# Attention with ALiBi and a spline feed-forward block: negated maxima taken from the bias instruction, and the batches written out

**Profiler page.** One profiled execution on the slowest core, in us unless ns is written; L12 is line 12 of the kernel. 1 busy time (PEld: TensorE's weight loads), 2 busy tenths in 40 slices (PEclk: granted clock), 3 DMA queues, 4 the chain that ended last, 5 costly groups with the idle time before them and its releaser, 6 DMA issues. The chain is left out here.

```text
span 876.1 us, 15410 instructions
## 1 busy us (share of the span) xinstructions
PE 712.3 (81%) x4884; PEld 562.1 (64%) x4884; DVE 547.9 (63%) x1337; ACT 429.0 (49%) x961; POOL 349.7 (40%) x207
## 2 busy tenths in 40 slices
PE   5668878877788887798798778138896999999997
PEld 4556666665566665576576656026775888888886
DVE  5287879979779977969979884547532221321312
ACT  4257566657547756656856662124543233233331
POOL 2344434434334433435434441417314223524534
PEclk9878889999889998899999679657999999999999
DMA  7982374345375326365525941947435546524401
GB/s 243 216 191 38 86 149 117 44 79 88 85 192 74 48 50 118 77 170 73 74 51 119 232 171 64 328 130 241 112 117 166 164 130 214 168 73 132 144 1 49
DMA packets 53031, 109.90 MB, mean 125 GB/s; under 512 B 6360, under 2 KB 6616, under 8 KB 51416
## 3 DMA queue, kind: packets, MB, share of 16 engines
q1 hardware_dynamic: 52808, 108.82, 49.6%
q10 hardware_dynamic: 144, 0.07, 0.0%
HBM read 59.32 MB, written 25.17 MB: 96 GB/s over the span
## 5 line engine op out<-in xcount | busy, mean ns | idle before, releaser
L995 POOL TENSOR_TENSOR work<-work 128x1280 f16<-128x1280 f32 x64 | 168.1, 2626 | 263.1 <-DVE work L720 263.1
L908 ACT ACTIVATE work<-work,neg_max 128x128 f32<-128x128 f32 (+3 forms) x256 | 140.7, 551 | 183.6 <-DVE neg_max L713 183.6
L528 PE MATMUL bank<-ident,work 128*128 128x128 f16 x1280 | 115.1, 236 | 61.2 <-DVE work L727 56.6
L707 DVE CUSTOM_DVE_ANT_0 work<-bank,dist 128x128 f32<-128x128 f32 (+3 forms) x256 | 116.7, 488 | 67.3 <-PE bank L514 65.8
L1483 POOL TENSOR_TENSOR in_lo<-inner,in_hi 128x512 fp32r<-128x512 f32 x64 | 84.1, 1315 | 179.1 <-ACT in_hi L1386 179.1
L528 PEld LDWEIGHTS bank<-ident,work 128*128 128x128 f16 x1280 | 81.4, 106 | 108.4 <-DVE work L727 74.4
L1437 DVE TENSOR_TENSOR inner<-bank,silu 128x512 f32<-128x512 f32 x64 | 44.1, 689 | 134.3 <-ACT silu L1380 122.3
L1386 ACT CAST in_hi<-inner 128x512 fp32r<-128x512 f32 x64 | 39.7, 621 | 146.5 <-PE bank L1325 137.5
L917 ACT COPY work<-bank 128x768 f16<-128x768 f16 (+1 forms) x128 | 107.8, 891 | 2.8 <-PE bank L528 2.8
L514 PE MATMUL bank<-k_stack,q_stack 96*128 96x256 f32 (+2 forms) x256 | 80.8, 393 | 27.1 <-issue 9.4
L1323 PE MATMUL bank<-w_room,in_hi 128*128 128x512 f32 x256 | 100.4, 392 | 0.5 <-POOL in_lo L1483 0.5
(11 more groups left out here) (102 smaller groups left out, 1426.0 us busy)
## 6 DMA issues: line engine op xcount, KB each, us to landing
q_stack<-parts SPq DMA_DIRECT2D x48, 256.0 KB, 5.6
k_stack<-parts SPq DMA_DIRECT2D x48, 256.0 KB, 5.6
z<-xt_scratch SPq DMA_DIRECT2D x128, 88.0 KB
x_in<-x SPq DMA_DIRECT2D x32, 256.0 KB, 4.6
xt_scratch<-xt_room SPq DMA_DIRECT2D x8, 1024.0 KB, 6.5
xt_room<-xt_scratch SPq DMA_DIRECT2D x6, 1024.0 KB, 8.1
factor<-c_basis SPq DMA_DIRECT2D x5, 1024.0 KB, 10.9
taps<-windows SPq DMA_DIRECT2D x5, 1024.0 KB, 12.9
```

What stands on the lines that cost most here:

```text
L528: mm = pe.transpose(pt_bank[i % 2][:, (part * n + k) * P:(part * n + k + 1) * P], probs16[:, s % 2, part, OFF[i] + k * P:OFF[i] + (k + 1) ...
L707: dve.tensor_tensor_reduce(probs[:, s % 2, OFF[i]:OFF[i] + n], score_bank[i % 2][:, 0:n], dist[:, S - n:S], 1.0, -3.4e38, ALU.add, ALU.max ...
L908: e = act.activation(tile, tile, ACT.Exp, bias=neg_max[:, s % 2, i:i + 1], scale=slope(s), accum_out=row_sum[:, s % 4, i:i + 1])
L995: pool.tensor_tensor(probs16[:, s % 2, 1, :], probs[:, s % 2, :], probs16[:, s % 2, 0, :], ALU.subtract).then_inc(lo_ready, 1)
```

**Old kernel.**

| quantity | value |
|---|---|
| median of three runs | 878.96 us (874.43 to 881.38) |
| the profiled execution's own time | 878.33 us |
| its span in the trace | 876.1 us |
| busy over the span | TensorE 712.3, VectorE 547.9, ScalarE 429.0, GpSimd 349.7 us |
| busy between 88 and 432 us (344 us) | TensorE 284.4, VectorE 292.3, ScalarE 217.3, GpSimd 146.9 us |
| granted TensorE clock, 88 to 200, 200 to 316, 316 to 432 us | 0.92, 0.93, 0.94 |
| granted TensorE clock, 600 to 876 us | 0.98 |
| instructions counted | 15410 |

**Reference program.**

```python
xn = layernorm(x)
q, k, v = xn @ Wq + bq, xn @ Wk + bk, xn @ Wv + bv          # 16 heads of 32
scores = einsum('bhqd,bhkd->bhqk', q, k) / sqrt(32)
scores += slope[h] * (key - (s - 1))                         # ALiBi
scores = where(causal, scores, finfo.min)
attn = softmax(scores)                                       # exp(scores - max) / sum
x + einsum('bhqk,bhkd->bhqd', attn, v) @ Wo + bo + down(silu(gate(xn)) * up(xn))
```

**Change tried.** The instruction that adds the distances now multiplies the sum by minus the slope and keeps the row minimum, which is the negated maximum as it stands. The tile that it leaves is thus scaled and negated, and the exponential takes it with the scale -1. The separate multiplication is gone. ScalarE waits for each tile's minimum, where it waited for the four negated maxima together. On all five engines the register loop over batches 1 to 3 becomes a Python loop, so that the instructions of the batches are written out.

```diff
-        row_max = sb("row_max", [P, 2, QT], F32)
...
-            with pe.Fori(1, B) as b:
+            for b in range(1, B):
...
                     dve.tensor_tensor_reduce(
                         probs[:, s % 2, OFF[i]:OFF[i] + n], score_bank[i % 2][:, 0:n], dist[:, S - n:S],
-                        1.0, -3.4e38, ALU.add, ALU.max, row_max[:, s % 2, i:i + 1]).then_inc(t_done, 1)
-
-            def negate_max(b, s):
-                dve.wait_ge(t_done, 64 * b + 4 * s + 4)
-                dve.tensor_scalar(neg_max[:, s % 2, :], row_max[:, s % 2, :], -slope(s), None,
-                                  ALU.mult).then_inc(nm_ready, 1)
+                        -slope(s), 3.4e38, ALU.add, ALU.min, neg_max[:, s % 2, i:i + 1]).then_inc(t_done, 1)
...
                     bias_and_max(b, s, (2, 3))
-                    negate_max(b, s)
...
             def exponentials(b, s):
-                act.wait_ge(nm_ready, H * b + s + 1)
                 if later(b) or s >= 4:
                     act.wait_ge(av_read, H * b + s - 3)
                 for i in range(QT):
+                    act.wait_ge(t_done, 64 * b + 4 * s + i + 1)
                     tile = probs[:, s % 2, OFF[i]:OFF[i] + (i + 1) * P]
                     e = act.activation(tile, tile, ACT.Exp, bias=neg_max[:, s % 2, i:i + 1],
-                                       scale=slope(s), accum_out=row_sum[:, s % 4, i:i + 1])
+                                       scale=-1.0, accum_out=row_sum[:, s % 4, i:i + 1])
```

More of the change, by code:

```diff
@@ L439, in attention @@
          pj_full, ln_stats, ln_mv, ln_var, rstd_ready, xn_ready, xh_ready,
-         full_ready, ql_ready, v_rest, v_mid, vh_ready, v_done, s_full, t_done, nm_ready, p_ready, hi_ready,
+         full_ready, ql_ready, v_rest, v_mid, vh_ready, v_done, s_full, t_done, p_ready, hi_ready,
          lo_ready, pt_full, av_full, av_read, ctx_ready, ch_ready) = sems(
@@ L443, in attention @@
             "ln_var", "rstd_ready", "xn_ready", "xh_ready", "full_ready", "ql_ready", "v_rest", "v_mid",
-            "vh_ready", "v_done", "s_full", "t_done", "nm_ready", "p_ready", "p_hi_ready", "p_lo_ready",
+            "vh_ready", "v_done", "s_full", "t_done", "p_ready", "p_hi_ready", "p_lo_ready",
             "pt_full", "av_full", "av_read", "ctx_ready", "ch_ready")
@@ L849, in _ @@
                 step(0, s, False, False)
-            with dve.Fori(1, B) as b:
+            for b in range(1, B):
                 for s in range(HALF, H):
@@ L966, in _ @@
                 step(0, s, False)
-            with act.Fori(1, B) as b:
+            for b in range(1, B):
                 for s in range(HALF, H):
@@ L1023, in _ @@
                 step(0, s, False, False)
-            with pool.Fori(1, B) as b:
+            for b in range(1, B):
                 for s in range(HALF, H):
@@ L1093, in _ @@
             stack(0, 2)
-            with sp.Fori(1, B) as b:
+            for b in range(1, B):
                 for t in range(QT):
```

**Effect.** Change in run time: -3.9%.

The changed kernel takes 843.62 us (median of four runs, 841.95 to 845.87), the kernel before 878.01 us. The ratio is 0.9607, with a 95% interval of 0.9571 to 0.9643: 34.4 us, or 3.9%, faster. The span of its profiled execution is 844.1 us.

What follows compares the result with a forecast made beforehand. VectorE (busy 292 of 344 us) and TensorE (284) were taken to share the limit in attention, with TensorE limiting afterwards. Gains of 40 (copy wait) + 8 (clock) + 2 (loops) = 50 us gave 879 - 50 = 829 us, range 802 to 856.

Steps and rivals of the forecast that it cites:

- The negation waited inside its own execution for GpSimd: Attention stage, VectorE: the four-number negation, 1.37 us on average, 78.3 us over 57 steps, waits for GpSimd's subtraction to end.
- The wait should vanish and not move on: Attention stage, VectorE: without the negation, no later operation waits for GpSimd instead, so all 78.3 us leave VectorE.
- Some 40 of the 51.3 us that TensorE waits for the copy will go: Attention stage: VectorE's copy of turned probabilities comes about 1.5 us earlier per step, saving TensorE 40 us; then TensorE limits.
- The clock, 8 us: Fewer idle gaps lift TensorE's granted clock from 0.92 to 0.94 in attention, perhaps 8 us on some 370 us of matmul.
- The loops, 2 us: Writing out the loops over batches drops register arithmetic, counted as 2 us.
- The feared cost of fetching three times as much attention code: Slower case: 56 attention steps each stall 1.6 us on code fetch, gain halved, 944 us; slower by over 1%: 0.05.
- ScalarE's earlier start: Attention stage: ScalarE, waiting 154.3 us for negated maxima, starts exponentials tile by tile, so its copies come earlier; no separate size.

**Why the prediction was right in direction and range, and too large in its gain.**

The forecast was 829 us (802 to 856), a gain of 50 us as 40 + 8 + 2; measured were 843.6 us and 34.4 us.

**The main cause is the negation that is gone**, VectorE's separate multiplication of the four row maxima by minus the slope. With the loops kept and only the instruction change made, the kernel took 851.3 us against 880.0 (ratio 0.967). With only the batches written out it took 866.6 us (0.9858). VectorE's copy of the turned probabilities, which followed the negation, now comes earlier, and TensorE's wait before the transposes of the probabilities fell from 61.2 to 10.3 us.

**The negation waited inside its own execution for GpSimd: right.** It took 1.35 us on average for four elements per partition. With GpSimd's subtraction cut to a tenth of its columns, which leaves out part of the computation, and the negation kept, its median fell from 1596 to 171 ns. The Trainium skill, "SBUF — State Buffer", section "Who interferes with whom", says that VectorE and GpSimd share a pair of ports, held for a whole instruction, which VectorE needs for `tensor_scalar`, copy and cast in their two-port modes and, against a GpSimd instruction that reads SBUF, for those with two inputs in SBUF. The traces agree: the operations that grew are a `tensor_scalar` (542 to 891 ns) and two `tensor_tensor` with both inputs in SBUF (292 to 630, 437 to 826 ns), while the reduction from PSUM stayed at 522 to 527 ns.

**"The wait should vanish and not move on": this step failed.** I read it from a copy that ran beside GpSimd at full pace, but that copy reads PSUM. Of the 86.1 us that the negation had taken, 39.6 us came back: the context multiplication, 18.7 to 40.3 us, the subtraction of the value parts, 14.0 to 26.4, and the normalization of x, 8.0 to 13.6. What this cost in time was not measured by itself. TensorE idled 18.9 us before the transposes of the next x against 10.9, but that this comes from the longer normalization is not shown: in the changed kernel with the rest of q and k formed ahead of that of the probabilities on GpSimd, its mean is back at 536 ns, and the same wait is 20.1 us. Why it rose stays open.

**"Some 40 of the 51.3 us that TensorE waits for the copy will go": right, but not the end of the sum.** In the changed kernel 8.0 us of this wait are left. The sum left out what TensorE would wait for next: before the scores its idle time grew from 27.1 to 41.5 us, since it now reaches nine of the sixteen groups of four heads before the stacked k, which comes by DMA transfers, has arrived. Waits for that k rose from 4.8 to 22.5 us, while 7.3 us of waits behind the loop's branches went. That this chain holds the kernel was shown by forming the rest of q and k ahead of that of the probabilities on GpSimd: 817.8 us, ratio 0.9304, with these 22.5 us down to 0.9. That order is worth 26 us on top of the change, more than the 14.4 us that had come back: TensorE's idle time before the scores is 16.5 us shorter and its busy time 14.4 us, at a granted clock of 0.940 in place of 0.912.

**The clock, 8 us: the size came, partly by luck.** The difference between the clock of about 0.93 in attention and the 0.98 of the feed-forward stage, on 370 us of matmul, would be some 19 us; the forecast took 8 "by that difference" without saying why. TensorE's busy time fell by 8.7 us. In the two profiled executions its granted clock over the span is 0.912 against 0.909, and between 40 us and the end of attention 0.91 against 0.90, far from 0.98. Over all runs it is 0.912 to 0.919 against 0.897 to 0.911, so a small rise is there; how much of the 8.7 us it explains was not separated. In the kernel that forms the rest of q and k first the span's clock is 0.940, and 0.96 between 40 and 490 us.

**The loops, 2 us: mis-sized.** I counted register arithmetic. TensorE's queue showed two taken branches of 3.4 and 4.7 us in the kernel before. Written out alone, the batches save 13.4 us; on top of the instruction change, about 5.5. The feared cost of fetching three times as much attention code, up to 90 us, did not appear.

**ScalarE's earlier start: worth nothing.** With all exponentials held until the fourth tile's minimum, the changed kernel took 845.1 us, not distinguishable from 843.6.

**What to carry to other kernels.**

An instruction of four elements per partition that takes 1.6 us is waiting, not working: here it took 0.17 us once nothing held it up. Before counting its time as freed, list every later instruction of the same engine that needs what it waited for; an instruction that reads PSUM is no witness for one that reads SBUF twice.

When the wait that sets a pipeline's pace is removed, look at once for the chain that ends next latest, here transfers for which the matmul already waited 0.6 to 1.0 us before the change. On an engine that runs its work in order, try putting the operation that feeds a transfer ahead of a long one: here that gave 26 us.

Busy time of an engine is not a price: in the kernel that forms the rest of q and k first, VectorE is busy 513.2 us against 505.1 in the changed kernel, and it is 26 us faster.

**What the runs showed of the hardware that I had not expected.**

A taken branch of TensorE's loop cost 3.4 and 4.7 us in the kernel before and 4.9 and 5.0 us with the instruction change and the loops kept, the one at the loop's end 83 ns. VectorE's branches in the same loop cost 55 to 63 ns. The Trainium skill, "Advanced Engine Details and Errata", section "Control Flow Timing", gives a compare-and-branch about 108 ns; the branch that was not taken is near that and VectorE's are about half of it, but TensorE's taken ones are some 32 to 46 times that, and the measurement decides.

A VectorE multiplication of 128 elements per partition, 292 ns by itself, took up to 1382 ns beside GpSimd.
